# Two 16x64-head attention layers: softmax inverses spread through DRAM, value projection and first mask moved in the step

**Trace summary.** The page is one execution under the profiler, slowest core; times in us unless marked ns, Lnnn a source line. Parts: engine busy times, 40 slices in busy tenths (PEclk is TensorE's granted clock), DMA queues, the critical chain, the costliest instruction groups (busy, mean ns, idle before and its releaser), DMA issues. The chain is left out here.

```text
span 2205.0 us, 37324 instructions
## 1 busy us (share of the span) xinstructions
PE 1954.8 (89%) x12447; PEld 1164.0 (53%) x12447; DVE 1396.6 (63%) x3189; ACT 1111.8 (50%) x2819; POOL 672.8 (31%) x965
## 2 busy tenths in 40 slices
PE   6779999989997788867999998887999999699996
PEld 3535455434443455645666666665666666344443
DVE  6468889745453665487666666675666665566673
ACT  4325555644431467333555554432666666266763
POOL 7453432111102441300111111734433332523312
PEclk9959999999998799888999999896999999699997
DMA  1044132088661331001000000101000000443421
GB/s 43 4 106 92 49 81 52 2 200 198 155 155 31 93 89 39 26 10 38 2 1 1 2 1 5 36 23 45 1 1 1 1 1 1 107 90 76 87 55 31
DMA packets 118059, 111.96 MB, mean 51 GB/s; under 512 B 56165, under 2 KB 93840, under 8 KB 115856
## 3 DMA queue, kind: packets, MB, share of 16 engines
q1 hardware_dynamic: 79984, 91.76, 17.4%
q0 software_dynamic: 4608, 16.78, 3.1%
q10 hardware_dynamic: 33280, 1.05, 0.7%
HBM read 93.36 MB, written 15.20 MB: 49 GB/s over the span
## 5 line engine op out<-in xcount | busy, mean ns | idle before, releaser
L1126 DVE TENSOR_REDUCE L_xattn_mx<-L_xattn_psS 128x1 f32<-128x512 f32 x512 | 326.3, 683 | 119.3 <-PE L_xattn_psS L1264 115.5
L1374 ACT ACTIVATE L_xattn_PT<-L_xattn_psT 128x512 f32<-128x512 f32 x512 | 283.2, 600 | 95.6 <-PE L_xattn_psT L1276 89.9
L747 ACT ACTIVATE L_attn_pr<-L_attn_psS,L_attn_negm 128x256 f32<-128x256 f32 (+1 forms) x512 | 221.9, 445 | 52.8 <-PE L_attn_psS L658 34.2
L1264 PE MATMUL L_xattn_psS<-L_xattn_KR,L_xattn_QR 72*128 72x512 bf16 x512 | 212.4, 420 | 33.2 <-DMA L_xattn_QR<-L_xattn_q_parts 16.7
L521 DVE TENSOR_REDUCE L_attn_negm<-L_attn_psS 128x2 f32<-128x512 f32 x256 | 165.0, 686 | 116.4 <-PE L_attn_psS L648 116.2
L1276 PE MATMUL L_xattn_psT<-L_xattn_QR,L_xattn_KR 75*128 75x256 bf16 x1024 | 197.8, 278 | 3.8 <-ACT L_xattn_PT L1374 1.6
L1290 PE MATMUL L_xattn_psO<-L_xattn_PT,L_xattn_V 128*32 128x256 f32 x2048 | 190.9, 394 | 3.1 <-ACT L_xattn_PT L1374 1.1
L648 PE MATMUL L_attn_psS<-L_attn_qk 64*128 64x256 f32 x1024 | 145.6, 402 | 9.3 <-ACT L_attn_pr L747 9.2
L2296 DVE TENSOR_TENSOR L_ffn_act<-L_ffn_act,L_ffn_cwb 128x512 f32<-128x512 f32 x128 | 85.1, 689 | 100.6 <-ACT L_ffn_act L2464 76.7
L445 POOL TENSOR_TENSOR L_attn_qk<-L_attn_rotc,L_attn_rots 128x512 f32<-128x512 f32 x64 | 81.1, 1267 | 209.9 <-DVE L_attn_rotc L509 160.8
L2464 ACT ACTIVATE L_ffn_act<-L_ffn_psU 128x512 f32<-128x512 f32 (+1 forms) x132 | 78.4, 597 | 131.8 <-PE L_ffn_psU L2395 127.9
(11 more groups left out here) (625 smaller groups left out, 3889.2 us busy)
## 6 DMA issues: line engine op xcount, KB each, us to landing
L_ffn_cwb<-L_ffn_weights_by_expert SPq DMA_DIRECT2D x32, 512.0 KB
L_ffn_cwb<-L_ffn_weights_by_expert POOLq DMA_DIRECT2D x32, 512.0 KB, 10.0
L_xattn_KR<-L_xattn_k_parts SPq DMA_DIRECT2D x84, 192.0 KB
L_xattn_QR<-L_xattn_q_parts SPq DMA_DIRECT2D x28, 288.0 KB
L_xattn_k_parts<-L_xattn_ks SPq DMA_DIRECT2D x48, 128.0 KB, 2.4
L_attn_QR<-L_attn_q_parts SPq DMA_DIRECT2D x14, 288.0 KB
L_attn_KR<-L_attn_k_parts SPq DMA_DIRECT2D x42, 96.0 KB
L_xattn_q_parts<-L_xattn_qs SPq DMA_DIRECT2D x48, 64.0 KB, 2.1
```

Source lines behind the costliest of these rows:

```text
L747: ins = nc.scalar.activation(pr[n % 3][:, r, t, 0:width], psS[(2 * n + r) % 3][:, t, 0:width], ACT.Exp, bias=negm[:, n % 4, t, r:r + 1], a ...
L1126: nc.vector.reduce_max(mx[:, b % 2, u, hd:hd + 1], psS[n % 2][:], AX.X).then_inc(s_used, 1)
L1264: ins = nc.tensor.matmul(psS[n % 2][:, i * keys:(i + 1) * keys], QR[b % NB][0:PAIR, hd, t * P:(t + 1) * P], KR[b % NB][0:PAIR, hd, :], sta ...
L1374: nc.scalar.activation(PT[n % NPT][:, 2 * u:2 * u + 2], psT[i % NPS][:], ACT.Exp).then_inc(exp_ready, 1)
```

**Old kernel.**

| what | value |
|---|---|
| time, median of 3 | 2207.51 us (2204.32 to 2214.64) |
| span of the profiled execution | 2205.0 us |
| TensorE (PE) busy, whole span | 1954.8 us, 89% |
| causal layer, stretch 1060 to 1340 us | PE busy 272.59 of 280 us, 54 steps begun, granted clock 1.00 |
| rotary layer, stretch 1600 to 1860 us | PE busy 253.90 of 260 us, granted clock 1.00 |
| L541 multiply | x128, 1050.7 to 1879.9 us |
| scores (L648) waiting for the exponentials (L747), 1060 to 1340 us | 7.4 us, 22 times |
| value projection (L631) waiting for a bank (L509), 1600 to 1860 us | 5.5 us, 12 times |
| DMA queue q10 (ScalarE's) | 33280 packets, 1.05 MB |
| DMA busy in 1060 to 1340 us | 1% |

**Task.**

```python
# layer 6, L2_attn: x [8, 256, 128]
s = jnp.einsum('bhid,bhjd->bhij', q * scale, k)   # q, k, v = x @ Wq, x @ Wkv
p = jnp.where(causal_mask, 0.0, jnp.exp(s - s.max(-1)))
out = jnp.einsum('bhij,bhjd->bhid', p, v) / (p.sum(-1) + 1e-8)
x = x + out.reshape(b, 256, 1024) @ Wo + bo
# layer 9, L3_attn: h = layernorm(x); q, k, v through rank-64 projections, rotary on q and k
attn = softmax(rope(q) @ rope(k).T / 8)
x = x + h + (attn @ v).reshape(b, 256, 1024) @ w_out.T
```

**Modification.** The inverses no longer pass GpSimd, TensorE and ScalarE. SyncE stores the 128 x 4 inverses of a pair to DRAM, waits for the store, and loads them back with each row repeated over 64 partitions. The multiply of a pair moves from the middle of step n+2 to the start of step n+3, ahead of that step's maxima, and there are three spread buffers. Without a mask the value projection runs after the turning of the probabilities; with the mask, the first head's mask goes ahead of the weighing and the second's behind it.

```diff
@@ -317,9 +317,10 @@
         for t in range(TB):
             slots[base + NP + 3 + 2 * t].append([("O", b, t)])
     for n in range(0, LAST):
-        slots[n].sort(key=lambda group: group[0][0] != "P")
+        slots[n].sort(key=lambda group: (group[0][0] != "P", group[0][0] == "V" and not causal))
     early = {n: [group for group in slots[n] if n < 0 or group[0][0] == "P"] for n in slots}
-    late = {n: [group for group in slots[n] if n >= 0 and group[0][0] != "P"] for n in slots}
+    late = {n: [group for group in slots[n] if n >= 0 and group[0][0] != "P" and (causal or group[0][0] != "V")] for n in slots}
+    last = {n: [group for group in slots[n] if n >= 0 and group[0][0] == "V" and not causal] for n in slots}
     place = {job: n for n, job in enumerate(job for n in range(FIRST, LAST) for group in slots[n] for job in group)}
 
     with ExitStack() as es:
@@ -344,22 +345,23 @@
         h, hT = [sb(f"hn{i}", [P, TB, D]) for i in range(2)], [sb(f"hT{i}", [P, S]) for i in range(2)]
         qk = [sb(f"qk{i}", [P, NP, 2, S]) for i in range(2)]
         V = [sb(f"V{i}", [P, TB, H * DH]) for i in range(2)]
-        negm, ssum, inv = (sb(v, [P, 4, TB, 2]) for v in ("negm", "ssum", "inv"))
-        rinv = [sb(f"rinv{i}", [P, TB, 2, DH]) for i in range(3)]
+        negm, ssum, inv = (sb(v, [P, 4, *shape]) for v, shape in (("negm", (TB, 2)), ("ssum", (TB, 2)), ("inv", (2, TB))))
         pr = [sb(f"pr{i}", [P, 2, TB, S]) for i in range(3)]
         prT = [sb(f"prT{i}", [P, 2, 2 * S]) for i in range(2)]
         warm = sb("warm", [P, 1])
-        spread, aoT = [sb(f"spread{i}", [P, S]) for i in range(2)], [sb(f"aoT{i}", [P, NP, S]) for i in range(2)]
+        spread, aoT = [sb(f"spread{i}", [P, S]) for i in range(3)], [sb(f"aoT{i}", [P, NP, S]) for i in range(2)]
+        inv_dram = nc.dram_tensor(f"{pre}_inverses", (4, 2, TB, P), F32, kind="Internal").ap()
         psS = [ps(f"psS{i}", [P, TB, S]) for i in range(3)]
         psT = [ps(f"psT{i}", [P, 2 * S]) for i in range(2)]
-        psOR = ps("psOR", [P, 2, S])
+        psO = ps("psO", [P, S])
         psA = [ps(f"psA{i}", [P, 2, S]) for i in range(2)]
         names = ("v_loaded", "rope_loaded", "o_loaded", "mask_set", "pool_chain", "dve_chain", "moments", "rooted", "first_h", "h_ready", "hi_ready", "added",
                  "job_ready", "qk_ready", "s_ready", "negm_ready", "mask_done", "exp_ready", "p_turned", "prT_ready", "pv_done",
-                 "inverted", "rinv_ready", "r_ready", "spread_ready", "ao_ready")
+                 "inverted", "inv_staged", "ao_ready")
         (v_loaded, rope_loaded, o_loaded, mask_set, pool_chain, dve_chain, moments, rooted, first_h, h_ready, hi_ready, added,
          job_ready, qk_ready, s_ready, negm_ready, mask_done, exp_ready, p_turned, prT_ready, pv_done,
-         inverted, rinv_ready, r_ready, spread_ready, ao_ready) = (sem(n) for n in names)
+         inverted, inv_staged, ao_ready) = (sem(n) for n in names)
+        inv_spread = [sem(f"inv_spread{i}") for i in range(3)]
         bank_read = [sem(f"bank_read{i}") for i in range(2)]
         half_loaded, wq_scaled = sem("half_loaded"), [sem(f"wq_scaled{i}") for i in range(2)]
         block = es.enter_context(nc.Block())
@@ -378,6 +380,10 @@
 
         def await_bank(eng, job):
             wait(eng, read_sem(job), place[job] // 2)
+
+        def await_spread(eng, n):
+            if n >= 0:
+                eng.wait_ge(inv_spread[n % 3], 16 * (n // 3 + 1))
 
         @block.sync
         def _(sp):
@@ -390,6 +396,14 @@
             if causal:
                 sp.dma_start(bo[:], rows(d[f"{pre}_bo"]).to_broadcast((P, D))).then_inc(o_loaded, 16)
             m.fetch_next(sp)
+            for n in range(NN):
+                sp.wait_ge(inverted, n + 1)
+                await_spread(sp, n - 3)
+                sp.dma_start(inv_dram[n % 4].rearrange("r t p -> p (r t)"), inv[:, n % 4].rearrange("p r t -> p (r t)"), allow_slow_non_contiguous=True).then_inc(inv_staged, 16)
+                sp.wait_ge(inv_staged, 16 * (n + 1))
+                wait(sp, ao_ready, n - 2)
+                src = inv_dram[n % 4].rearrange("r t p -> r (t p)")[:, None, :].to_broadcast((2, DH, S))
+                sp.dma_start(spread[n % 3][:], src).then_inc(inv_spread[n % 3], 16)
 
         def await_half(eng, i):
             if i == 0:
@@ -443,11 +457,6 @@
                 await_read(pool, ("P", b, 2 * j + 1))
                 wait(pool, s_ready, H * (b - 1))
                 nc.gpsimd.tensor_tensor(qk[b % 2][:, j], rotc[n % 2][:], rots[n % 2][:], ALU.add).then_inc(qk_ready, 1)
-
-            def widen(n):
-                pool.wait_ge(inverted, n + 1)
-                wait(pool, r_ready, n - 2)
-                nc.gpsimd.tensor_copy(rinv[n % 3][:], inv[:, n % 4, :, :, None].to_broadcast((P, TB, 2, DH))).then_inc(rinv_ready, 1)
 
             if not causal:
                 norm(0)
@@ -463,8 +472,6 @@
                     kind, b, j = group[0]
                     if kind == "P" and not causal:
                         rotate(b, j // 2)
-                if 0 <= n - 1 < NN:
-                    widen(n - 1)
                 b, at = n // NP + 2, n % NP
                 if n >= 0 and at == 2:
                     if b - 2 < B:
@@ -528,17 +535,18 @@
 
             def invert(n):
                 dve.wait_ge(exp_ready, 2 * n + 2)
-                wait(dve, rinv_ready, n - 3)
+                wait(dve, inv_staged, 16 * (n - 3))
                 if causal:
                     link(nc.vector.tensor_scalar(ssum[:, n % 4], ssum[:, n % 4], 1e-8, None, ALU.add))
-                nc.vector.reciprocal(inv[:, n % 4], ssum[:, n % 4]).then_inc(inverted, 1)
+                nc.vector.reciprocal(inv[:, n % 4].rearrange("p r t -> p t r"), ssum[:, n % 4]).then_inc(inverted, 1)
 
             def combine(n):
                 b, j = n // NP, n % NP
                 dve.wait_ge(pv_done, n + 1)
+                await_spread(dve, n)
                 if j == 0 and b >= 2:
                     await_job(dve, ("O", b - 2, TB - 1))
-                nc.vector.tensor_tensor(aoT[b % 2][:, j], psOR[:, 0], spread[n % 2][:], ALU.mult).then_inc(ao_ready, 1)
+                nc.vector.tensor_tensor(aoT[b % 2][:, j], psO[:], spread[n % 3][:], ALU.mult).then_inc(ao_ready, 1)
 
             if not causal:
                 find_moments(0)
@@ -549,6 +557,8 @@
             for n in range(FIRST, LAST):
                 if causal and 0 <= n - 2 < NN:
                     copy_turned(n - 2)
+                if 0 <= n - 3 < NN:
+                    combine(n - 3)
                 if 0 <= n < NN:
                     maxima(n)
                 for group in early[n]:
@@ -556,9 +566,7 @@
                         read(job)
                 if 0 <= n - 1 < NN:
                     invert(n - 1)
-                if 0 <= n - 2 < NN:
-                    combine(n - 2)
-                for group in late[n]:
+                for group in late[n] + last[n]:
                     for job in group:
                         read(job)
                 b, at = n // NP + 2, n % NP
@@ -649,14 +657,13 @@
                         if t == TB - 1:
                             ins.then_inc(s_ready, 1)
 
-            def block_later(n):
+            def block_later(n, r):
                 if n == 0:
                     pe.wait_ge(mask_set, 1)
-                for r in range(2):
-                    pe.wait_ge(negm_ready, 2 * n + r + 1)
-                    for t in range(TB):
-                        ins = nc.tensor.matmul(psS[(2 * n + r) % 3][:, t, t * P:(t + 1) * P], m.identb[:], maskb[:], start=False, stop=True, skip_group_check=True)
-                    ins.then_inc(mask_done, 1)
+                pe.wait_ge(negm_ready, 2 * n + r + 1)
+                for t in range(TB):
+                    ins = nc.tensor.matmul(psS[(2 * n + r) % 3][:, t, t * P:(t + 1) * P], m.identb[:], maskb[:], start=False, stop=True, skip_group_check=True)
+                ins.then_inc(mask_done, 1)
 
             def turn_probs(n):
                 for r in range(2):
@@ -673,38 +680,33 @@
                 if j % 4 == 0:
                     for i in range(2):
                         await_read(pe, ("V", b, 2 * (j // 4) + i))
-                pe.wait_ge(spread_ready, n + 1)
+                wait(pe, ao_ready, n)
                 for k in range(2):
                     first = k * P if causal else 0
                     width = S - first
                     for r in range(2):
                         hd = 2 * j + r
                         pe.wait_ge(prT_ready, 2 * n + r + 1)
-                        ins = nc.tensor.matmul(psOR[r * DH:(r + 1) * DH, 0, first:S], V[b % 2][:, k, hd * DH:(hd + 1) * DH], prT[n % 2][:, r, k * S:k * S + width], start=(k == 0), stop=(k == 1))
+                        ins = nc.tensor.matmul(psO[r * DH:(r + 1) * DH, first:S], V[b % 2][:, k, hd * DH:(hd + 1) * DH], prT[n % 2][:, r, k * S:k * S + width], start=(k == 0), stop=(k == 1))
```

(22 more changed lines are left out.)

**After the run.** Change in run time: +27.0%.

The changed kernel took 2807.05 us (2802.85 to 2811.04) against 2208.57 us before: ratio 1.270, 95% interval 1.267 to 1.274. That is 598.5 us more, where 45 us less was forecast.

What follows compares the result with a forecast made beforehand. Both layers were taken as bound by TensorE at full clock, so work leaving its queue shortens the step. Savings 35 + 5 + 9 + 7 less costs 6 + 5 gave 45 us: 2207.5 to 2162 us, range 2143 to 2194.

Steps and rivals of the forecast that it cites:

- how long the store takes: SyncE's store of the inverses to DRAM: lands in 2.6 us, like a store of 1024 32-byte packets, so it stays hidden.
- The rival named in the forecast: Store of 512 single 4-byte elements takes 5.5 us, SyncE's loop of some 6 us sets the step: about 2320 us; slower overall 0.12.
- how long an inverse has until its multiply: From inverse ready at 1129.9 to its use at the start of the second step after: some 6.5 us, enough for both DMAs.
- the load back: SyncE's load of the stored inverses from DRAM: lands in 2.2 us, about 5 us with store and waits, hidden.
- The saving on TensorE: Two transposes of the widened inverses leave TensorE's queue: 0.27 us a step, 35 us over 128 steps.
- the waits around them: Waits for the widened inverses, and the weighing's for ScalarE's copy, go with the transposes: estimated 5 us more saved.
- the longer pipeline: At the end of each layer the DMAs are not hidden: perhaps 3 us lost each, 6 together.
- the multiply ahead of the maxima: On VectorE the multiply delays the maxima, and the first mask may wait for them: about 5 us lost.
- The two changes of order: Earlier first mask ends the scores' wait for exponentials (causal, 9 us); later value projection ends its bank wait (rotary, 7 us).

**Why the prediction was wrong.**

The forecast was 45 us faster, 2162 us in a range of 2143 to 2194; measured were 2807 us. Taken by steps:

**The step that failed: how long the store takes.** The prediction took the price of the store of the inverses from another one of the same trace, 1024 packets of 32 bytes that land in 2.6 us, and so found SyncE's loop (store, wait, load) at some 3 us, hidden in a step of over 4. The store of 512 4-byte inverses lands in 8.3 us. The loop then takes 9.7 us a pair: 8.0 us of waiting for the store, 0.6 for the inverse, 0.9 for two issues. It became the step: 9.6 and 9.9 us in the two layers where they had run at 5.1 and 5.4, and that is 568 of the 599 us. This is the main cause, and the runs show it: with the same 2 KB stored as 128 pieces of 16 bytes instead of 512 of 4, and nothing else changed, the store landed in 2.9 us and the kernel took 2218.9 us instead of 2807 (the inverses then lie in another order than the load expects, so that run prices the DMA and is no usable kernel; the same holds for all fast runs below that store and load). The rival named in the forecast was this very store, but at 5.5 us, and with a time of about 2320 us, so even the way to the slow side was priced at a fifth of what came. The forecast also said how long an inverse has until its multiply, 6.5 us; with both DMAs in order that was 6.9 and 9.7 us for two pairs that follow one another, so this was not what failed.

The known store had more pieces than this one, 1024 for 512, so their number was no safe thing to go by. With the load split in two, 512 pieces of 16 bytes landed in 2.5 us (2170.5 us in all), and 512 pieces of 4 bytes set 64 bytes apart in 1.8 us (2166.1 us in all). What the known store did not have is 4-byte pieces side by side. Moving them is not what takes long: with the 4-byte store and two loads, no DMA engine moved anything for 7.7 of the 9.9 us between a store and the load that waited for it. What the store waits for in that time is open. The Trainium skill, "DMA: Bandwidth & Descriptors", section "Rules for kernel authors", says that a strided last dimension is lowered to one descriptor per element and should be rearranged to be contiguous. The trace agrees with the first half: the packets of the run rose by 202281 - 118059 = 84222, or 658 a pair, for 512 elements, 128 rows of the load and 18 more. Contiguous 16-byte pieces took away 588 us of the loss, though at the price of the wrong order; but as seen, it wasn't the count of descriptors that cost. The same page of the Trainium skill, section "Specifications", says that below 512 bytes a DMA engine reads, modifies and writes. That alone is not slow here: pieces of 4 bytes set apart and of 16 bytes side by side landed in 1.8 and 1.7 us, each beside two loads of 64 KB.

**A second step was off: the load back.** It was taken at 2.2 us, from a 64 KB load of another layer in the same trace. Its 128 KB are read from two rows, each repeated 64 times, in one DMA. With the store at 16 bytes, a multiply that waited for it began some 5 us after its issue (5.2 us for the one issued at 1712.31 us), which left the multiply waiting 107.4 us in all and the kernel at 2218.9 us, no faster than before; as two DMAs of one row each they landed in 2.9 us, the wait was 26.4 us and the time 2166.5 us. The Trainium skill, "DMA: Bandwidth & Descriptors", section "Why a DMA increments its semaphore by 16 and not by 1", says that the number of DMA engines is the largest number up to 16 that divides the outermost dimension of both sides; by that rule the single load would run on 2 engines and each half on 16. The times agree, and so does the count of packets, though no view here shows the engines one by one: with the load in two, the packets of the queue rose by 3840, 30 a pair, for the same 128 rows of 1 KB. One closing packet for each engine would make just that, 2 x 16 in place of 2.

**The saving on TensorE was right in its sum, not in its place.** Removing the transposes of the inverses (0.27 us a step) and the waits around them, less what the longer pipeline and the multiply ahead of the maxima cost, was put at 29 us. With both DMAs put right (16-byte store, two loads) the ratio to the kernel before is 0.982, with the mask and the value projection alone moved 0.993; the difference, 1.1% or about 24 us, is what the other spreading of the inverses, with its multiply ahead of the maxima, is worth when its DMAs are in order. The forecast took 0.27 us a step in both layers, some 17 us in each. Between these two runs, the 63 steps of the causal layer shrank by 7.3 us (308.5 to 301.2) and those of the rotary one by 25.9 (335.7 to 309.8). That they add up to the forecast is in part luck; why the layers differ is open.

**The two changes of order were right.** Moving the first head's mask and the value projection was put at 9 + 7 = 16 us. Alone, on the kernel before, the two gave 17.5 us, with 10.3 us less in the steps of the causal layer and 6.6 in those of the rotary one: the scores no longer waited for the exponentials (7.4 us in 280 us of the causal layer), nor the value projection for its bank (5.5 us in 260 us of the rotary one).

**The forecast of the mechanism that feeds on a late DMA was missing.** The multiply was moved ahead of the maxima. On VectorE everything of the step stands behind it, so a late load stalls maxima, masks, exponentials and scores. The prediction priced this at 5 us, for loads that come in time; of loads that come late it said only how slow SyncE's loop would be. What the place of the multiply costs beside a late load isn't shown by itself, as no run moved it back; SyncE's own waits in the causal layer name only the store and the inverse.

With the inverses stored apart and loaded by two DMAs the time is 2166.1 us, 4 us from the 2162 that were forecast, but that kernel multiplies by wrong values, and no correct one with such a store was timed. Two durations were borrowed from transfers that looked alike: that of the store cost 588 us (2807 to 2218.9), that of the load a further 52 (to 2166.5).

**What to carry to other kernels.**

A DMA in a loop that waits for its landing sets a floor for the loop: add up issue, landing and the next issue, and take the landing from a transfer of the same layout (here 8.3 us, where a look-alike gave 2.6), or measure the one DMA by itself before building on it. Don't store single 4-byte values side by side in DRAM from many partitions: pieces of 16 bytes, or values 64 bytes apart, landed in 1.7 to 2.5 us beside two loads of 64 KB. Either way the values lie otherwise than a plain contiguous load wants them, and that load has to be priced too; no run here did. When a small row is spread over many partitions, issue one load per source row rather than one with an outer dimension of two, once the store ahead of it lands quickly (beside the slow one the split cost 283 us), and consider putting what waits for a DMA behind, not ahead of, the work that doesn't need it (read from the chain of waits here, and not tried in a run).

**What the runs showed of the hardware that was not expected.**

- 512 writes of 4 bytes: 8.3 us to landing side by side, 1.8 us at a distance of 64 bytes (beside split loads). 512 of 16 bytes side by side: 2.5 us; 128 of 16 bytes: 1.7 us.
- Splitting the load has opposite signs: with the slow store it cost 283 us (2807 to 3090, the wait for the store up from 8.0 to 9.9 us a pair), with the healthy one it gained 52 us (2218.9 to 2166.5). The cause of the first is open.
- A good part of the slow store's time passes with the DMA engines idle: 7.7 of 9.9 us beside two loads, the last 3.1 of 8.2 us beside the single one.
- Beside the slow store the load is slow too. Over the run, the 112 multiplies whose wait ended with a load began 8.6 us (median) after its issue; with the 16-byte store 81 of them began 5.0 us after it. One of the longest: in the rotary layer of the changed kernel a load issued at 2004.29 us (the 81st) was followed by its multiply (also the 81st) only at 2016.01, just when the next store, issued at 2007.11, had landed (the next load went out at 2016.12). The profile names no releaser for this multiply, and the DMA engines moved nothing in the last 4 us:

```profile
2004.29 0.51 SPq L406 DMA_DIRECT2D L_attn_spread<-L_attn_inverses  x1
2007.11 0.36 SPq L402 DMA_DIRECT2D L_attn_inverses<-L_attn_inv  x1
2016.12 0.51 SPq L406 DMA_DIRECT2D L_attn_spread<-L_attn_inverses  x1
```

```profile
2016.01 0.42 DVE L549 TENSOR_TENSOR L_attn_aoT<-L_attn_psO,L_attn_spread 128x256 f32<-128x256 f32 x1 [4.48 <-issue]
```

```profile
2012.00:2016.00 4.00, 0.81 (x8) 0.41 (x4) 0.00 (x0) 0.00 (x0) 0.00 (x0) 1.00 0.00 0
```
